# Norm, projection and router products in shared stages; GELU experts on gathered tiles; a scan step with six live weight columns

## The diff under test

Four parts. (1) In the scan, the 126 rows are ordered by token, then state. A sweep adds only the contribution of its own token to the later tokens: ScalarE scales 6 columns instead of 126, VectorE makes a second set of 6 columns in place of the 126x65 `ttt_zw`, and the products have as many output rows as are filled; z is added to itself. The last sweep of a chunk keeps the old form. The results go to memory in two transfers a chunk instead of six. (2) The norm works in two halves of three tiles; the projection before it and the router's products after it move into its stage, statistics are read per tile as the projection leaves it, and two norms' gain and shift move from VectorE rows to ScalarE's copies to columns. (3) The GELU layer gathers each token's row into one of 9 tiles of 128 rows, each of one expert, as the last layer does; a bias product replaces the gated bias stage, and the next layer's weights are loaded after the last tile. (4) The last layer writes its three choices into three planes without adding, and three planes are read back.

```diff
-def normalise_columns(nc, k, src, dst, cols, eps, gain=None, shift=None, loads=None):
+def normalise_columns(nc, k, src, eps, w=None, finish=None, direct=False, col_gain=None, col_shift=None, gate=None, loads=None):
...
+            for b in range(B):
+                if finish is not None:
+                    dve.wait_ge(tile_ready, TPB * (b + 1))
+                    finish(V, step, slice(b * TPB, (b + 1) * TPB))
+                for t in range(b * TPB, (b + 1) * TPB):
+                    if w is not None and finish is None:
+                        dve.wait_ge(tile_ready, t + 1)
+                        if not direct:
+                            V.tensor_tensor(src[:, t, :], k.ps[0:R, t, 0:D], src[:, t, :], ALU.add).then_inc(added, 1)
+                            dve.wait_ge(added, t + 1)
+                    step.start(V.bn_stats(k.stats[:, t, :], rows_of(t)))
+                step.wait()
+                for t in range(b * TPB, (b + 1) * TPB):
+                    V.bn_aggr(k.mv[:, t, :], k.stats[:, t, :]).then_inc(aggregated, 1)
...
-                if gain is not None:
-                    step(ins)
-                    step(V.tensor_tensor(dst[:, t, :], dst[:, t, :], gain, ALU.mult))
-                    ins = V.tensor_tensor(dst[:, t, :], dst[:, t, :], shift, ALU.add)
...
+            if gate is not None:
+                for t in range(NT):
...
+                    gate_logits(mm, k, gate, t).then_inc(logits, 1)
...
+                    nc.scalar.activation(columns_of(n), bank, ACT.Identity, scale=col_gain[:, n % 2:n % 2 + 1], bias=col_shift[:, n % 2:n % 2 + 1]
+                                         ).then_inc(act_copied, 1)
...
-                        mm(z_bank, lhs[:, :], q_[:, :], start=True, stop=False)
-                        pe.wait_ge(zw_ready, m + 1)
-                        mm(z_bank, lhs[:, :], zw[:, :], start=False, stop=True).then_inc(mm_ready, 1)
...
+                        else:
+                            filled = RJ if i == 0 else NJ * (i + 2)
+                            mm(z_bank[0:filled], for_token(0, i + 1, filled), q_[:, :], start=True, stop=False)
+                            pe.wait_ge(zw_ready, m + 1)
+                            mm(z_bank[0:filled], for_token(1, i + 1, filled), zs[:, 1:HD + 2], start=False, stop=True).then_inc(mm_ready, 1)
...
-                        nc.scalar.activation(lhs[:, :], (inner_x if i == C - 1 else inner[p])[:, :], ACT.Copy, scale=r2[m % 2][:, :]).then_inc(lhs_ready, 1)
...
+                            nc.scalar.activation(live(0), inner[p][:, NJ * (i + 1):NJ * (i + 2)], ACT.Copy, scale=r2[m % 2][:, :]).then_inc(lhs_ready, 1)
...
+                            dve.wait_ge(lhs_ready, m + 1)
+                            V.scalar_tensor_tensor(live(1), live(0), w[:, :], r2[m % 2][:, :].broadcast_to([RJ, NJ]), ALU.mult, ALU.mult
+                                                   ).then_inc(zw_ready, 1)
...
-        normalise_columns(nc, k, k.xn, k.xn, k.xt, 1e-6, post_g, post_b, loads=lambda sp: swiglu_loads(sp, k, a, 1))
-        project(nc, k, w_out, dst=k.xn)
-        normalise_columns(nc, k, k.xn, k.xn, k.xt, 1e-6, norm_g, norm_b)
-        project(nc, k, w_up, add_to=k.h)
+        normalise_columns(nc, k, k.xn, 1e-6, col_gain=post_g, col_shift=post_b, loads=lambda sp: swiglu_loads(sp, k, a, 1))
+        normalise_columns(nc, k, None, 1e-6, w=w_out, direct=True, col_gain=norm_g, col_shift=norm_b)
+        swiglu_normalise(nc, k, w_up)
...
+                for m in range(T):                          # gelu_experts, TensorE; T = 9
+                    if m + 1 < T:
+                        up(m + 1)                           # 4 products of 384 columns
+                    turn_h(m)                               # 6 transposes
+                    if m + 2 < T:
+                        turn(m + 2)                         # 2 transposes
...
+                    if m:
+                        down(m - 1)                         # 6 products of 192 columns, and the bias row
+                down(T - 1)
...
+                quant_weights(nc, k, step)                  # gelu_experts, VectorE, ahead of the tiles
...
-    normalise_columns(nc, k, k.h, k.xn, k.xt, 1e-5)
-    router(nc, k, 1, 4, 1)
-    run_experts(nc, k, a, FFN[1], FFN[2])
-    gated_bias(nc, k, 4, k.b2[1])
+    normalise_columns(nc, k, k.h, 1e-5, w=k.ca_wp, gate=1)
...
+        gelu_router(nc, k, rows, source, target, expert_of)
+        gelu_experts(nc, k, a, rows, source, target, expert_of)
...
-                        pool.indirect_dma_start(own_.sums[m % 2], bass.IndirectOffsetOnAxis(ap=slots.target[:, m:m + 1], axis=0), y[m % 4][:, :], None,
-                                                compute_op=ALU.add).then_inc(own_.sent[m % 4], 16)
+                        pool.indirect_dma_start(own_.choices, bass.IndirectOffsetOnAxis(ap=slots.target[:, m:m + 1], axis=0), y[m % 4][:, :], None
+                                                ).then_inc(own_.sent[m % 4], 16)
```

More of the change, by code:

```diff
@@ L215, in _ @@
             step = Steps(dve, dve_done)
[L216 to L229 removed]
+            for b in range(B):
[12 more added lines that the diff above has]
+                    V.bn_aggr(k.mv[:, t, :], k.stats[:, t, :]).then_inc(aggregated, 1)
+            for t in range(NT):
+                if t % TPB == 0:
+                    dve.wait_ge(rstd_ready, t // TPB + 1)
+                V.tensor_scalar(k.xn[:, t, :], rows_of(t), k.mv[:, t, 0:1], k.rstd[:, t, 0:1], ALU.subtract, ALU.mult).then_inc(row_ready, 1)
             dve.wait_ge(bank_ready, 4)
[L231 removed]
+            if col_gain is not None:
+                V.tensor_scalar(columns_of(3), k.ps[0:KC, turn_banks[3], 0:S], col_gain[:, 1:2], col_shift[:, 1:2], ALU.mult, ALU.add).then_inc(dve_copied, 1)
+            else:
+                V.tensor_copy(columns_of(3), k.ps[0:KC, turn_banks[3], 0:S]).then_inc(dve_copied, 1)
             dve.wait_ge(dve_copied, 1)
@@ L235, in _ @@
         def _(pool):
[L236 to L239, removed]
+            for b in range(B):
+                ts = slice(b * TPB, (b + 1) * TPB)
+                pool.wait_ge(aggregated, TPB * (b + 1))
+                nc.gpsimd.tensor_scalar(k.rstd[:, ts, :], k.mv[:, ts, 1:2], 1.0, eps, ALU.mult, ALU.add).then_inc(rstd_eps, 1)
+                pool.wait_ge(rstd_eps, b + 1)
+                nc.gpsimd.tensor_tensor(k.rstd[:, ts, 0], k.rstd[:, ts, 0], k.neg_half[0:R, 0:TPB], ALU.pow).then_inc(rstd_ready, 1)
         @block.tensor
         def _(pe):
+            mm = nc.tensor.matmul
+            if w is not None:
+                for t in range(NT):
+                    mm(k.ps[0:R, t, 0:D], k.xt[0:KC, 0, t * R:(t + 1) * R], w[0:KC, 0, :], start=True, stop=False)
+                    mm(k.ps[0:R, t, 0:D], k.xt[0:kk, 1, t * R:(t + 1) * R], w[0:kk, 1, :], start=False, stop=True).then_inc(tile_ready, 1)
             for t in range(NT):
@@ L505, in _ @@
                     mm(k.ps[0:R, ROW_BANKS[t], 0:D], yt[:, 0, b, j * R:(j + 1) * R], wf[:, 0, :], start=False, stop=True).then_inc(rows_ready, 1)
[L508 to L527, removed]
 NH0, HD = 3, 64
@@ L688, in ttt_attention @@
         ktm = room.take([HD + 1, 2, NJ, RJ])
-        kt = [k.sb(f"kt{p}", [HD + 1, 3, NJ, C], F32, c) for p in range(2)]
+        kt = [k.sb(f"kt{p}", [HD + 1, 3, C, NJ], F32, c) for p in range(2)]
         rows = [k.sb(f"rows{p}", [RJ, 3 * (HD + 1) + 1], F32, c) for p in range(2)]
@@ L699, in ttt_attention @@
         lhs = k.sb("ttt_lhs", [RJ, RJ], F32, c)
+        step_lhs = [k.sb(f"step_lhs{n}", [RJ, NJ * (2 * C - 1)], F32, c) for n in range(2)]
         v = k.sb("ttt_v", [RJ, 1], F32, c)
@@ L713, in ttt_attention @@
         eg = k.sb("eg", [RJ, NJ, HD], F32, c)
-        z0 = [k.sb(f"z0_{p}", [RJ, HD], F32, c) for p in range(2)]
+        z0 = k.sb("z0", [RJ, HD], F32, c)[:, :]
         zs = k.sb("ttt_z", [RJ, HD + 2], F32, c)
@@ L757, in _ @@
                     step.start(G.memset(inner_q[1][:, :], 0.0))
+                    for x in step_lhs:
+                        step.start(G.memset(x[:, :], 0.0))
                     step.wait()
@@ L1266, in ternary_weights @@
     size, inv = k.ta_size[:, 1:2], k.ta_size[:, 2:3]
-    step(V.tensor_scalar(size, k.ps[:, 7, 0:1], 1.0 / (3 * D * D), TERNARY_EPS, ALU.mult, ALU.add))
     step(V.reciprocal(inv, size))
@@ L1413, in __init__ @@
         self.token_rows = nc.dram_tensor(name + "_token_rows", [B * S, D + EXP], F32).ap()
-        self.sums = [nc.dram_tensor(f"{name}_sums{n}", [B * S + 128, D], F32).ap() for n in range(2)]
+        self.sums = [nc.dram_tensor(f"{name}_sums{n}", [B * S + 128, D], F32).ap() for n in range(2)] if name == "swiglu" else None
+        self.choices = nc.dram_tensor(name + "_choices", [top * B * S + tiles * 128, D], F32).ap() if name == "gn" else None
         self.rows_out = k.ctx.enter_context(nc.semaphore(name + "_rows_out"))
@@ L1812, in _ @@
                 for t in range(NT):
+                    dve.wait_ge(tile_ready, t + 1)
```

(21 more changed lines are left out.)

675 lines of the change are left out of this document (422 added, 253 removed).

## What the kernel has to compute

```python
# layer 0, attention: a scan over the tokens, 2 x 3 = 6 independent states of 64 x 64
def step(carry, ins):
    W, bb = carry
    q, k, v, e = ins
    Z = jnp.einsum('bhd,bhde->bhe', k, W) + bb[:, :, 0, :]
    g = _ln_l2_grad(Z, v - k, ttt_g, ttt_b)
    e4 = e[:, :, None, None]
    Wn = W - e4 * (k[..., :, None] * g[..., None, :])
    bn = bb - e4 * g[:, :, None, :]
    Zq = jnp.einsum('bhd,bhde->bhe', q, Wn) + bn[:, :, 0, :]
    out = q + _ln(Zq, ttt_g, ttt_b)
    return ((Wn, bn), out)
_, ys = jax.lax.scan(step, (W1_0, b1_0), xs)
t = ys.transpose(1, 0, 2, 3).reshape(B, S, A)
t = _ln(t, post_g, post_b) @ Wo
out = _ln(t, norm_g, norm_b)
return out @ W_up + b_up

# layer 1, feed-forward: each token takes one of 4 experts
gate_logits = jnp.einsum('bte,en->btn', x, Wg) + bg
top = jnp.argmax(gate_logits, axis=-1)
h = jax.nn.gelu(jnp.einsum('bte,neh->nbth', x, W1) + b1[:, None, None, :], approximate=False)   # 192 -> 768
y = jnp.einsum('nbth,nhe->nbte', h, W2) + b2[:, None, None, :]
out = jnp.einsum('nbte,btn->bte', y, jax.nn.one_hot(top, N_EXP, dtype=x.dtype))

# layer 3, feed-forward: one shared expert, and 3 of 16 routed ones for each token
probs = jax.nn.softmax(scores, axis=-1)
topv, topi = jax.lax.top_k(probs, 3)
```

## Baseline

| what | value |
|---|---|
| time of the profiled execution | 2016.58 us |
| its span | 2014.8 us, 29296 instructions |
| busy: PE, DVE, ACT, POOL | 71%, 62%, 40%, 24% of the span |
| granted TensorE clock, mean | 0.829 of full |
| the scan's last sum, DVE L1127 (126x64) | x336, 291 ns each, 130.2 us idle before it, released by PE |
| the scan's matrix scaling, ACT L1011 (126x126) | x320, 401 ns each |
| the scan's narrow step, DVE L1054 (126x1) | x336, 212 ns each |
| stretch 1210 to 1365 us (GELU experts and after) | PE busy 130.53 of 155 us, granted clock 0.89 |
| stretch 1880 to 1990 us (last layer's experts) | PE busy 96.88 and POOL 82.70 of 110 us, clock 1.00 |

### One profiled run, no edit

One profiled execution on the slowest core, in us unless ns is written; L12 is line 12 of the kernel. 1 busy time (PEld: TensorE's weight loads), 2 busy tenths in 40 slices (PEclk: granted clock), 3 DMA queues, 4 the chain that ended last, 5 costly groups with the idle time before them and its releaser, 6 DMA issues. The chain is left out here.

```text
span 2014.8 us, 29296 instructions
## 1 busy us (share of the span) xinstructions
PE 1424.5 (71%) x7334; PEld 993.6 (49%) x7404; DVE 1244.9 (62%) x6131; ACT 813.5 (40%) x2618; POOL 473.6 (24%) x798
## 2 busy tenths in 40 slices
PE   4778888888888888844799559962222486545884
PEld 3445555555555555533566347841222476334663
DVE  4257777777777777746455433159999422666443
ACT  0234444444444444410222122138898211342552
POOL 6211111111111111100455300001111032100585
PEclk8689999999999999965899779975555588655997
DMA  4520000000000000042233511200000023700144
GB/s 92 133 88 2 2 2 2 2 2 2 2 2 2 2 2 2 2 122 65 34 47 46 103 35 24 47 24 1 0 1 1 11 75 89 189 1 11 37 56 63
DMA packets 64368, 71.60 MB, mean 36 GB/s; under 512 B 14173, under 2 KB 54091, under 8 KB 64037
## 3 DMA queue, kind: packets, MB, share of 16 engines
q1 hardware_dynamic: 47679, 52.11, 10.3%
q0 software_dynamic: 15424, 16.30, 5.5%
q10 hardware_dynamic: 1102, 1.35, 0.2%
HBM read 56.25 MB, written 13.48 MB: 35 GB/s over the span
## 5 line engine op out<-in xcount | busy, mean ns | idle before, releaser
L949 PE MATMUL ps<-idle 128*128 128x512 bf16 x1466 | 378.9, 380 | 5.7 <-PEq L67 1.9
L929 POOL TENSOR_TENSOR ttt_pz<-ttt_z,g_row 126x64 f32<-126x64 f32 x336 | 118.9, 354 | 617.8 <-DVE ttt_z L1127 610.9
L1004 ACT ACTIVATE ttt_junk_a<-ttt_z 126x65 f32<-126x65 f32 x336 | 86.9, 258 | 376.4 <-DVE ttt_z L1127 376.4
L949 PEld LDWEIGHTS ps<-idle 128*128 128x128 bf16 x1536 | 153.9, 109 | 106.4 <-issue 3.9
L989 PE MATMUL ps<-ttt_q,ttt_lhs 126*126 126x65 f32 x672 | 143.9, 296 | 87.8 <-ACT ttt_lhs L1011 79.1
L989 PEld LDWEIGHTS ps<-ttt_q,ttt_lhs 126*126 126x126 f32 x672 | 99.2, 187 | 170.5 <-ACT ttt_lhs L1011 170.5
L1127 DVE SCALAR_TENSOR_TENSOR ttt_z<-ps,z 126x64 f32<-126x64 f32 x336 | 97.7, 291 | 130.2 <-PE ps L991 130.2
L991 PE MATMUL ps<-ttt_zw,ttt_lhs 126*126 126x65 f32 x672 | 145.5, 298 | 0.8
L1011 ACT ACTIVATE ttt_lhs<-inner,ttt_r 126x126 f32<-126x126 f32 x320 | 128.3, 401 | 4.8
L2473 PE MATMUL ps<-qa_v,qa_pt 111*111 111x16 bf16 x216 | 24.3, 243 | 145.3 <-ACT qa_pt L2542 145.3
L1044 DVE CUSTOM_DVE_ANT_0 ttt_junk<-ttt_z,rows 126x64 f32<-126x64 f32 x336 | 110.6, 329 | 0.0
(11 more groups left out here) (622 smaller groups left out, 3537.2 us busy)
## 6 DMA issues: line engine op xcount, KB each, us to landing
swiglu_w<-in_L_ffn_mlp_w_dram SPq DMA_DIRECT2D x16, 576.0 KB
w<-in_L_ffn_W_dram SPq DMA_DIRECT2D x8, 768.0 KB
swiglu_w<-in_L_ffn_mlp_w_dram SPq DMA_DIRECT2D x2, 2304.0 KB
w<-in_L_ffn_W_dram SPq DMA_DIRECT2D x8, 576.0 KB
gn_w<-in_L_ffn_fc_w_dram SPq DMA_DIRECT2D x16, 288.0 KB, 8.8
gn_w<-in_L_ffn_fc_w_dram SPq DMA_DIRECT2D x1, 4608.0 KB, 25.9
w<-in_L_ffn_W_dram SPq DMA_DIRECT2D x8, 384.0 KB
ttt_rows<-outr SPq DMA_DIRECT2D x102, 5.2 KB
```

What stands on the lines that cost most here:

```text
L929: G.tensor_tensor(pz[:, 0:HD], z, g2_row[:, :], ALU.mult).then_inc(pz_ready, 1)
L949: mm(k.ps[:, 1, :], k.idle[:, 0:128], k.idle[:, :], start=True, stop=True)
L1004: nc.scalar.activation(junk_a[:, :], zs[:, 0:HD + 1], ACT.Square, scale=HD ** -0.5, accum_out=v[:, :]).then_inc(v_ready, 1)
```

## Timing with the edit

Faster: a run takes 5.1% less time than it did.

The kernel after takes 1912.51 us, the median of 4 runs (1909.89 to 1917.66), beside 2016.66 us for the kernel before in 4 runs (2015.38 to 2018.44). The ratio is 0.9486 with a 95% interval from 0.9463 to 0.9509: 104 us less. The time lies inside the range, 9.5 us under the predicted 1922 us.

| stretch (by its first and last instruction in both traces) | before, us | after, us | difference | forecast |
|---|---|---|---|---|
| scan, first sweep to last z | 750.5 | 712.7 | -37.8 | -31 |
| GELU: copy of the router's logits to the next norm's statistics | 116.0 | 90.5 | -25.5 | -23 |
| last layer: first lanes to the output transfer | 150.4 | 138.5 | -11.9 | -2 |
| what is left of the span: norms, projections and routers above all | 997.9 | 970.7 | -27.2 | -39 |
| span of the profiled execution | 2014.8 | 1912.4 | -102.4 | -95 |

A forecast was written before the change was run, and what follows sets the result against it. The prediction took a chain of short dependent steps as the bound, set by what each sweep, stage or tile waits for last. Gains of 31 + 23 + 39 + 2 = 95 us gave 1922 us, range 1897 to 1947.

The forecast's parts named there:

- VectorE's last operand in the scan: Scan: the second product waits for this 126x65 row set; six columns take 0.08 us off each of 320 sweeps, 26 us.
- Narrower products: Scan: weight loads with fewer columns may give a little more, 5 us added as a guess.
- ScalarE's shorter scaling: Scan: brings nothing by itself, since it only has to be there before VectorE needs it.
- the rival: Scan: shorter scaling becomes a link, each sweep waits once more, 144 us against 64 gained, 2097 us; chance of slower 0.03.
- The GELU layer: Gathered tiles: 63 us for 9 tiles plus 34 us for the rest, 97 us instead of 120, a gain of 23 us.
- The norms: Ten norms in halves: 39 us gained, 16 from hidden roots, 9 from gain and shift, 14 from joins.
- the roots: Ten norms: halving hides the 1.33 us inverse root behind the other half, 16 us gained.
- The last layer: Scatters no longer wait for each other, but a third plane is read and added: 2 us gained.

## Looking back

### Why the prediction was right, and where its terms were wrong

The time was forecast at 1922 us and measured at 1912.51 us: right in direction and inside the range. The main cause is that chains of steps that wait for one another became shorter: 37.8 us in the scan, 25.5 in the GELU layer, 11.9 in the last layer and about 25 in the norms with their projections and routers, of 102.4 us of the span in all. That the sum (95 us) came so near is partly luck: the scan gained 7 us more than forecast and the last layer 10 more, the norms 14 less, and about 4 us came off around the scan, which no term held.

- **VectorE's last operand in the scan: the mechanism right, a little too large.** The operand that VectorE makes last in a sweep was said to set when the second product starts, and 0.08 us a sweep, 26 us, were to come off with six columns instead of 126x65. With the 126x65 operand put back alone the scan took 18.8 us longer. The six-column operation takes 225 ns in the mean, not the 212 ns of the one-column step that stood for it; 320 x (288 - 225) ns is 20 us.
- **Narrower products: the step that was undersized.** Weights and output rows that go only as far as the tokens already reached (18 to 126 instead of always 126) were put at 5 us as a guess, with nothing read of what loads and passes make of the wait of z for TensorE. With all 126 columns loaded in every sweep, and nothing else changed, the scan took 23.3 us longer; a load went from a mean of 143 to 186 ns and a pass of the second product from 258 to 297 ns. Loads and passes both sit between VectorE's operand and z, so what each saves comes off the sweep. How much of it is the load and how much the product's fewer output rows isn't parted: one number sets both. The Trainium skill, page "TensorE: Matmul & The Clock Gate", section "LDWEIGHTS (loading the stationary operand)", says that a load's time goes with the columns and not with the depth of the contraction. The trace of the kernel after agrees on both: loads of 126 columns take 189 ns at a depth of 65 and 190 at 126, and at a depth of 126 the time falls to 94 ns for 18 columns, 0.89 ns a column. By the page's formula 126 columns would be an estimated 105 ns; for these fp32 loads a fixed part of some 78 ns comes on top, and the measurement decides.
- **ScalarE's shorter scaling: rightly given nothing, and the rival fell.** It was feared that the scaling would become a link and cost 0.43 us a sweep. It ends 501.71 + 0.30 = 502.01 us in the sweep shown, VectorE's rows for the first product at 502.02, so it is not late. With the wide operand and the full columns both put back and the scaling still at 300 ns, the scan took 755.0 us, 4.5 more than the 750.5 before, and most sweeps took the same 2.21 us: no gain from it shows. Whether a scaling of 401 ns would be late in today's shorter sweep wasn't tried.
- **A cost in the scan that was not foreseen.** Those 4.5 us come with the new order of rows: three sweeps of each chunk, in which GpSimd copies rows for the next one, took 2.35 us in that run where they took 2.23 us before, 5.6 us in all, and the other sweeps were together 1.0 us shorter. What the copy may do to them is told below, with its lines. The scan's sum is 18.8 + 23.3 - 4.5 = 37.6 us, and 37.8 are measured, against 31.
- **The GELU layer: right.** 97 us were forecast for it against 120, a gain of 23. The tile takes 6.13 us where 7 were estimated from the columns, and the rest 35 us where 34 were; from the copy of the router's logits to the next norm it is 90.5 instead of 116.0 us (the 120 begin with the router's products, 4.7 us earlier, which are now part of a norm's stage). With the dense layer put back, all 4 experts over all tokens, the kernel takes 1938.59 us, 26.1 more. 4 us more lay there: the barrier at its end waited for SyncE.
- **The norms: the sum too large, about 25 for 39 us.** The 39 us were 16 for inverse roots hidden behind the other half of a norm, 9 for gain and shift moved off VectorE, and 14 for stages joined. The step that failed is that what VectorE and GpSimd save is gained at the end of the stage. A stage ends when its last engine is done, and in four norms that is SyncE, which issues weight loads. In the norm after the scan the work from the statistics to the last copy shrank from 11.7 us (884.09 to 895.81) to 6.2 us (842.57 to 848.73), but the first product after it came only 2.5 us sooner, since its wait for the barrier grew from 1.70 to 4.88 us. In the norm before the second layer's attention the wait grew from 3.1 to 5.0 us, and the norm took 10.5 us instead of 10.0: SyncE had four more issues there, for a bias of the gathered experts. In the norm before the last layer's attention it grew from 5.0 to 5.3 us, and in the kernel's first norm from 3.8 to 4.9. These growths make 6.4 of the 14 us that are missing. With the loads issued in longer stages, in three of these norms and at the GELU layer's end, the kernel takes 1899.25 us, 13.3 less; 10.2 us of waiting fell away at the three norms, about half of which had been there before the change. A second part is the roots: ten of 1.33 us are 13.3 us and not 16, and in the norm before the third layer's attention, which issues no loads and is joined to nothing, halving brought 8.31 - 7.05 = 1.26 us; at that rate ten norms would give an estimated 13 us. Where the rest went, some 5 us, stays open.
- **The last layer: a cost put at nothing.** Two us were given to it: scatters that no longer wait for each other, less a third plane to read. That an adding scatter itself costs more than a plain one was put at nothing, without a reason. It holds GpSimd 1.6 us and a plain one 1.0 us, 30 x 0.6 = 18 us at most, and 13.9 us came off the tiles. With adding put back and still no wait between the scatters, the stretch was 136.8 us, as long as the 136.5 before: the wait cost nothing, the adding all. The likely path is GpSimd, which gathers, scatters and makes the roots one behind the other: on that reading the tiles waited for it although it was busy 82.70 of 110 us and TensorE 96.88. That an adding scatter lands 1.2 us later may have a share; no run parts the two. The way from the last scatter to the output, with the third plane, grew by 2.0 us; 11.9 us are left.

### What to carry to other kernels

When a stage that ends in a barrier gets shorter, look at every engine in it, the one that only issues transfers too: after this change SyncE's issues held at least five barriers, and moving those of four into longer stages brought 13.3 us more. In a chain of dependent steps, price each link with its own rows (the load and the passes of a narrow product too), and put one link back at a time: here the two effects in the scan added up, 23.3 + 18.8 us beside 42.3 together. A lower busy share doesn't make an engine free: in the last layer GpSimd was less busy than TensorE, and yet 30 scatters that write instead of adding took 13.9 us off the tiles.

### What the runs showed of the hardware that was not expected

- **An indirect transfer that adds holds GpSimd longer than one that writes:** 1.60 against 1.00 us at the median, for 128 rows of 192 fp32 values, with the same targets.
- **One issue can hold SyncE for microseconds:** 4.40 us for one transfer of weights, beside 0.45 us for the next of the same layer, and 12.04 us (11.15 after) for the first of the zero-writes in front of the scan.
- **Most of ScalarE's time for a scaling doesn't go with the columns:** 300 ns for 126x6, six neighbouring columns of the matrix, and 401 ns for 126x126.
- **A sweep's length goes with the filled rows:** from z to z 2.01 us at 18 rows, 2.08 at 84 and 2.15 at 126 (medians over the chunks); but also 2.15 to 2.16 at 30, 36 and 42, where GpSimd copies for the next chunk, and 2.17 at 60. In the sweeps with the copy a VectorE reduction is stretched. The timeline of the kernel after, one sweep without the copy and one with it:

```profile
480.39 0.20 DVE L1094 CUSTOM_DVE_ANT_0 ttt_junk<-ttt_z,ttt_pz 126x64 f32<-126x64 f32 x1
...
482.27 0.39 POOL L976 COPY kt<-swiglu_w 65x126 f32<-65x126 f32 x1
...
482.41 0.34 DVE L1094 CUSTOM_DVE_ANT_0 ttt_junk<-ttt_z,ttt_pz 126x64 f32<-126x64 f32 x1
```

The same two operations by tile (count: shortest/median/longest ns, first and last start), kernel before:

```profile
L1048 DVE CUSTOM_DVE_ANT_0 ttt_junk<-ttt_z,ttt_pz x336: 197/200/226, 122.0 to 869.0; 126x64 f32<-126x64 f32 x168
...
L937 POOL COPY kt<-swiglu_w x48: 279/282/284, 129.2 to 835.5; 65x126 f32<-65x126 f32 x48
```

and after:

```profile
L1094 DVE CUSTOM_DVE_ANT_0 ttt_junk<-ttt_z,ttt_pz x336: 197/200/347, 120.3 to 829.5; 126x64 f32<-126x64 f32 x168
...
L976 POOL COPY kt<-swiglu_w x48: 388/395/400, 127.2 to 797.7; 65x126 f32<-65x126 f32 x48
```

With the new order of rows GpSimd's copy takes 395 ns instead of 282, and the reduction that meets it up to 347 ns where 226 was the longest before. At 0.14 us in 48 sweeps that would be 6.7 us, near the 5.6 us by which just these sweeps were longer than before when the narrow operand and the narrow products were both undone. That the copy is what stretches the reduction is read from the traces; no run took the copy's new form out alone. The Trainium skill, page "VectorE: DVE Perf Modes", section "Two Vector instructions with no wait between them", says that VectorE reads the second of two inputs in SBUF through an interface that it shares with GpSimd; the trace fits that, with the numbers above, and doesn't prove it.
